# Attention scores without block diagonal keys: every score product becomes a row tile of 32 rows

## The chip, the cores and the metric

One Trainium2 chip, all 8 cores; each core runs the same program on its own 4 of the 32 sequences ("streams") and no core waits for another. The metric is device microseconds of the slowest core. Profile rows are from one profiled execution; TensorE is written PE (its weight loads PEld), VectorE DVE, ScalarE ACT, GpSimd POOL, SyncE SP.

## The reference, cut to what matters

A decoder block on `x` [32, 128, 128] with a context of the same shape. Three attentions with 16 heads of 8 features follow one another, each with its residual and a layer norm, and then a mixture of 8 experts, 2 per token:

```python
x = layernorm(x + self_attn(x))            # 4 key heads, causal, inner layer norm
x = layernorm(x + cross_attn(x, ctx))      # 16 key heads, no mask
x = layernorm(x + ffn(x))                  # rope attention (4 key heads, causal), then the experts
# in each attention
scores = einsum(q, k) * 8 ** -0.5          # per head [128 queries, 128 keys]
attn = softmax(where(causal, scores, -big))
out = einsum(attn, v)
```

Per core that is 4 streams times 3 attentions, so 12 attentions, and then the experts on 512 tokens together.

## The kernel before, in words

Work is cut into 16 steps (`ORDER`): for each of 4 streams SELF, CONTEXT (keys and values of the cross attention), CROSS and ROPE. Each step is a list of stages (A1 to E1), and the tables `ORDERS` say by hand in which order each engine takes the stages of the different steps. Every engine is in order, so a stage that waits holds up all that stand behind it in its table.

Queries and keys lie in four slots of 32 rows (`SLOT`); a head uses 26 rows of its slot: three parts of 8 features (high, low, high, so that a product in fp32r keeps its precision) and two rows that carry the row maximum. After the transposes of A3 a query tile `Qs` is [128, 512]: slot c in rows 32c to 32c+31, group g in columns 128g to 128g+127, which gives 4 x 4 = 16 heads.

The stages that the change and the prediction speak of, each with PE's part first:

- A3 transposes queries (L508, 4 matmuls), and ACT copies them out to `Qs`; for CONTEXT the result is the key tile `KC` [128, 4, 128].
- A3k (SELF and ROPE) transposes the keys of the 4 key heads into one PSUM tile (L515). ACT copies each slot into its own diagonal block of `KD` [128, 4, 128] (L757, recorded under the copy helper's L692): four copies of 32 rows. All other blocks of `KD` were zeroed by POOL at the start (L1145).
- For CROSS the block diagonal tile is `KCD` [128, 4, 4, 128] of each stream. POOL zeroes it (L1164); once ACT has written `KC`, SP issues four DMAs for each stream that move the slots to their blocks (L425). CROSS waits for `kcd_done`, and `KC` has two buffers, so ACT waits for the DMAs of two streams before.
- A4 (halves A4a and A4b) makes the natural scores, queries in rows: for each g a matmul of all 128 rows, `Qs` of group g loaded and 512 columns of `KD` or `KCD` streamed (L533), so that the zero blocks keep the four heads of a group apart. SELF and ROPE first write the causal mask into the bank with a bf16 matmul (L532). Each of a half's two products has its bank `bS[g % 2]`, and DVE takes the maximum of the bank over the keys (L863) as soon as that product is done. PE may write a bank again when its maximum is taken.
- M1 and M2 (DVE) put the maximum into the query tile `T3`, and A5 transposes that again (L542) into `Qs`.
- B1 (halves B1a, B1b) makes the transposed scores, keys in rows: for SELF and ROPE one matmul for each slot c, with `KD` block c loaded and 512 columns of `Qs` streamed (L555); for CROSS 16 matmuls of 128 columns (L559). ACT takes the exponential (L768), and POOL cuts the causal part for SELF and ROPE.
- B2 multiplies with the values in column tiles: 128 rows by 32 columns, four tiles, one for each slot (L572, L576). C1 to C3 finish the attention.

A2 adds the input bias by a matmul of only 33 rows (L487). After the attentions the experts run (L623 to L627, L673).

Of the kernel before, what the change touches and what calls it, by code (L numbers as in the profile page):

```python
# [18 lines left out]
P = 128  # L19
# [118 lines left out]
def program(nc, x, xT_in, cT_in, w_self, w_crossq, w_crosskv, w_rope, w_out, bias_in, bias_out, feat_cols, tables, ident_in,  # L138
# [9 lines left out]
    with ExitStack() as ctx:  # L148
# [48 lines left out]
        KC = [sb(f"KC{b}", [P, 4, P], F32R) for b in range(2)]  # L197
        KCD = streams("KCD", [P, 4, 4, P], F32R)
# [15 lines left out]
        KD = pair("KD", [P, 4, P], F32R)  # L214
# [70 lines left out]
        zero_kcd = sem("zero_kcd")  # L285
        kcd_done = [sem(f"kcd_done{j}") for j in range(STREAMS)]
# [111 lines left out]
        def _(sp):  # L398
# [22 lines left out]
            sp.wait_ge(zero_kcd, 1)  # L421
            for j in range(STREAMS):
                sp.wait_ge(qk_evac, level(qk_evac, step_of(CONTEXT, j)))
                for c in range(4):
                    sp.dma_start(KCD[j][slot_rows(c, SLOT), :, c, :].bitcast(F32),  # L425
                                 KC[j % 2][slot_rows(c, SLOT), :, :].bitcast(F32)).then_inc(kcd_done[j], 16)

# [6 lines left out]
        def _(pe):  # L434
# [82 lines left out]

            def A4(n, half):


                k, j, b = kind_of(n), stream_of(n), turn(n)
                if half == 0:
                    if k == CROSS:
                        pe.wait_ge(qk_evac, level(qk_evac, n))
                        pe.wait_ge(kcd_done[j], 16 * 4)
                    else:
                        pe.wait_ge(k_evac, level(k_evac, n))
                for g in (2 * half, 2 * half + 1):
                    if before(n) is not None or g >= 2:
                        pe.wait_ge(s_max, level(s_max, n, g - 1))  # L530
                    if k != CROSS:
                        mm(bS[g % 2][:, :], ident_b[:, :], mask_b[:, :, :], start=True, stop=False)  # L532
                    mm(bS[g % 2][:, :], Qs[b][:, cols(g)], KCD[j][:, g, :, :] if k == CROSS else KD[b][:, :, :],  # L533
                       start=k == CROSS, stop=True).then_inc(s_done, 1)
# [11 lines left out]
            def B1(n, cs):  # L546
# [4 lines left out]
                for c in cs:  # L551
                    if before(n) is not None or c >= 2:
                        pe.wait_ge(exp_done, level(exp_done, n, c - 1))
                    if k != CROSS:
                        mm(bT[c % 2][:, :], KD[b][:, c, :], Qs[b][:, :], start=True, stop=True).then_inc(st_done, 1)  # L555
# [692 lines left out]
```

## Time and profile before

| | |
|---|---|
| median of 3 runs | 162.53 us (161.39 to 163.54) |
| span of the profiled execution, slowest core | 159.7 us (cores 156.7 to 159.7) |
| its own time | not listed apart from the span; the median lies 2.8 us above the span |
| PE, PEld busy | 143.6 us (90%), 101.4 us (64%) |
| DVE, ACT, POOL busy | 98.0, 88.8, 69.8 us |
| attentions | about 8 to 114 us of the span |
| experts and last layer norm | about 114 to 159.7 us |

How to read it: a matmul's record is longer than the time that it keeps PE from the next one, because matmuls are pipelined. What one costs in a row of its kind is the distance from start to start, and a PE shown busy is not always a PE at its limit.

### The profile page before, as it was taken

What the parts mean: (1) busy time and instruction counts of PE and PEld (TensorE: products, weight loads), DVE (VectorE), ACT (ScalarE), POOL (GpSimd) and SP (SyncE); (2) the same over time, 40 slices, a digit from 0 to 9 for tenths busy, and PEclk for the clock granted to TensorE, in tenths of its full rate; (3) what the DMA queues carried; (4) which work ended last, traced back from release to release, by engine and by line L of the source; (5) the groups of instructions that cost most, each with busy time, mean ns of one, the idle gap of its engine ahead of it and who ended that gap; (6) DMA issues with size and microseconds to landing.
All of it is one profiled execution on the core that took longest, in us unless ns stands there. A gap on an engine that the chain in (4) does not pass through costs nothing.

```text
span 159.7 us, 2722 instructions; the slowest of 8 cores (156.7 to 159.7 us)
## 1 busy us (share of the span) xinstructions
PE 143.6 (90%) x895; PEld 101.4 (64%) x901; DVE 98.0 (61%) x320; ACT 88.8 (56%) x199; POOL 69.8 (44%) x127
## 2 busy tenths in 40 slices
PE   6987999999999899999997789898889999999950
PEld 2344655555556698888884345553678888888840
DVE  0717134778788958495577977864738632444483
ACT  0455437889688657575758867864366433212200
POOL 8999033457362410203030955456243056663311
PEclk9999559999999999999999999999999999999995
DMA  3669995020202000000000000000000000000002
GB/s 63 154 151 222 269 304 131 0 70 0 61 5 52 17 0 0 4 0 0 4 2 0 0 2 0 4 0 0 0 4 0 0 0 0 6 0 0 0 0 66
DMA packets 6793, 6.36 MB, mean 40 GB/s; under 512 B 1115, under 2 KB 6491, under 8 KB 6524
## 3 DMA queue, kind: packets, MB, share of 16 engines
q1 hardware_dynamic: 6780, 6.19, 15.2%
q8 instruction: 7, 0.11, 0.3%
q14 instruction: 6, 0.05, 0.2%
HBM read 4.88 MB, written 0.26 MB: 32 GB/s over the span
## 4 chain that ended last, share of the span: by engine, by line
PE 75%; DVE 11%; ACT 6%; issue 2%; DMA 2%; SPq 0%; POOLq 0%; POOL 0%; DVEq 0%
PE bank L673 8%; PE bank L533 7%; PE bank L576 7%; PE bank L572 6%; PE bank L623 5%; PE bank L627 5%; PE bank L555 5%; PE bank L624 5%; PE bank L480 4%; PE bank L559 4%; PE bank L532 4%; PE bank L508 3%; DVE negmax L863 3%; PE bank L601 3%; PE bank L586 3%; PE bank L542 3%
## 5 line engine op out<-in xcount | busy, mean ns | idle before, releaser
L863 DVE TENSOR_REDUCE negmax<-bank 128x4 f32<-128x512 f32 x48 | 30.9, 684 | 11.6 <-PE bank L533 11.5
L768 ACT ACTIVATE PT<-bank 128x512 f32<-128x512 f32 x48 | 26.0, 595 | 6.1 <-PE bank L555 4.3
L1098 POOL TENSOR_SCALAR_AFFINE_SELECT PT<-PT 128x512 f32<-128x512 f32 x32 | 19.6, 640 | 14.6 <-ACT PT L768 14.5
L1117 POOL TENSOR_TENSOR rs_post<-rs_post,tab 128x2 f32<-128x2 f32 x8 | 5.6, 698 | 35.5 <-DVE rs_post L939 35.5
L1026 DVE TENSOR_TENSOR G<-sg,bank 128x512 f32<-128x512 f32 x16 | 11.0, 686 | 16.4 <-PE bank L627 14.0
L812 ACT ACTIVATE sg<-bank 128x512 f32<-128x512 f32 x16 | 9.5, 596 | 18.9 <-PE bank L627 18.9
L533 PE MATMUL bank<-KD,Qs 128*128 128x512 f32 x32 | 17.5, 607 | 0.0
L692 ACT ACTIVATE Qs<-bank 128x512 fp32r<-128x512 f32 x24 | 14.2, 599 | 6.0 <-PE bank L542 4.0
L673 PEld LDWEIGHTS bank<-w_f,G 128*128 128x128 f32 x128 | 15.4, 192 | 0.6
L673 PE MATMUL bank<-w_f,G 128*128 128x128 f32 x128 | 15.4, 275 | 0.0
L623 PE MATMUL bank<-hT_hi,w_hi 128*128 128x512 f32 (+1 forms) x36 | 14.1, 391 | 0.5 <-issue 0.5
L627 PE MATMUL bank<-hT_lo,w_hi 128*128 128x512 f32 (+1 forms) x36 | 13.4, 373 | 0.0
L624 PE MATMUL bank<-hT_hi,w_lo 128*128 128x512 f32 (+1 forms) x36 | 13.3, 370 | 0.0
L692 ACT ACTIVATE OTs<-bank 128x512 f32<-128x512 f32 x12 | 7.2, 598 | 11.0 <-PE bank L572 6.5
L555 PE MATMUL bank<-Qs,KD 128*128 128x512 f32 x32 | 12.3, 464 | 0.0
L1181 POOL TENSOR_TENSOR acc<-acc,yw 128x512 f32<-128x512 f32 x5 | 6.4, 1271 | 11.6 <-DVE yw L1033 11.6
L532 PE MATMUL bank<-mask_b,ident_b 128*128 128x512 bf16 x27 | 10.8, 399 | 0.6 <-ACT KD L692 0.6
L1129 POOL TENSOR_TENSOR w_lo<-w_f,w_hi 128x512 fp32r<-128x512 f32 x8 | 10.2, 1283 | 2.3 <-ACT w_hi L692 2.3
L572 PE MATMUL bank<-PT,VC 128*32 128x128 f32 x128 | 9.8, 276 | 0.0
L542 PE MATMUL bank<-ident_r,T 128*128 128x128 f32 x48 | 6.4, 257 | 3.8 <-DVE T L875 3.8
L440 PE MATMUL bank<-idle_b 128*128 128x512 bf16 x24 | 8.2, 486 | 1.3 <-DVE idle_b L970 1.3
L692 ACT ACTIVATE KD<-bank 32x128 fp32r<-32x128 f32 x32 | 8.6, 267 | 1.1 <-PE bank L515 0.7
(151 smaller groups left out, 296.7 us busy)
## 6 DMA issues: line engine op xcount, KB each, us to landing
w_f<-w_in SPq DMA_DIRECT2D x1, 2048.0 KB, 10.5
w_f<-w_in SPq DMA_DIRECT2D x1, 1024.0 KB, 13.8
KCD<-KC SPq DMA_DIRECT2D x16, 64.0 KB, 2.3
XLT<-xT_in SPq DMA_DIRECT2D x4, 64.0 KB, 3.1
CLT<-cT_in SPq DMA_DIRECT2D x4, 64.0 KB, 3.2
XL<-x SPq DMA_DIRECT2D x4, 64.0 KB, 3.2
out<-fin SPq DMA_DIRECT2D x4, 64.0 KB, 1.6
Wout<-w_out SPq DMA_DIRECT2D x1, 192.0 KB, 3.0
```

The lines of the kernel that those rows point to most:

```text
L532: mm(bS[g % 2][:, :], ident_b[:, :], mask_b[:, :, :], start=True, stop=False)
L533: mm(bS[g % 2][:, :], Qs[b][:, cols(g)], KCD[j][:, g, :, :] if k == CROSS else KD[b][:, :, :], start=k == CROSS, stop=True).then_inc(s_don ...
L555: mm(bT[c % 2][:, :], KD[b][:, c, :], Qs[b][:, :], start=True, stop=True).then_inc(st_done, 1)
L572: t = mm(bO[slot_rows(c, SLOT), cols(g)], VC[j][:, 4 * g + c, :], PT[b][c][:, cols(g)], start=True, stop=True, tile_position=(0, SLOT * c))
L623: mm(o, w13_hi[:, c:c + P], hT_hi[:, tokens], start=True, stop=False)
L624: mm(o, w13_lo[:, c:c + P], hT_hi[:, tokens], start=False, stop=False)
L627: t = mm(o, w13_hi[:, c:c + P], hT_lo[:, tokens], start=False, stop=True)
L673: t = mm(y_of(e, j), G[(FC * e + f) % 4][:, cols(j)], w2_f[:, (e * FC + f) * P:(e * FC + f + 1) * P], start=(f == 0), stop=(f == FC - 1))
L692: return nc.scalar.activation(out_, in_, ACT.Identity if "bias" in kw else ACT.Copy, **kw)
L768: nc.scalar.activation(PT[turn(n)][c][:, :], bT[c % 2][:, :], ACT.Exp, scale=SCALE).then_inc(exp_done, 1)
L863: V.tensor_reduce(negmax[turn(n)][:, c, :], v3(bS[c % 2][:, :], P), AX.X, ALU.max, negate=True).then_inc(s_max, 1)
L1098: G_.affine_select(out=pt, in_=pt, pattern=[[0, 4], [1, P]], compare_op=ALU.is_ge, fill=0.0, base=0, channel_multiplier=-1).then_inc(causa ...
```

## The change

The keys stay as the transposes left them. SELF and ROPE have one tile `KT` [128, 128] (one copy by ACT in place of four); CROSS uses `KC`, which now has a buffer for each stream. `KD`, `KCD`, their zeroing by POOL, the 16 DMAs and the waits for them are gone. Each score product takes the 32 rows of one slot of the keys and the same rows of `Qs`, at `tile_position=(32c, 0)`.

In A4 a bank now belongs to a slot c and not to a group g: the two masks of a half come first, and then 8 matmuls of 128 columns, alternating between the two slots of the half. Both products are done at the end of the half. In B1 the number of matmuls stays, each with 32 rows in place of 128. DVE writes its maxima with a stride of four elements.

```diff
-        KC = [sb(f"KC{b}", [P, 4, P], F32R) for b in range(2)]
-        KCD = streams("KCD", [P, 4, 4, P], F32R)
+        KC = streams("KC", [P, 4, P], F32R)
-        KD = pair("KD", [P, 4, P], F32R)
+        KT = pair("KT", [P, P], F32R)
...
-            sp.wait_ge(zero_kcd, 1)
-            for j in range(STREAMS):
-                sp.wait_ge(qk_evac, level(qk_evac, step_of(CONTEXT, j)))
-                for c in range(4):
-                    sp.dma_start(KCD[j][slot_rows(c, SLOT), :, c, :].bitcast(F32),
-                                 KC[j % 2][slot_rows(c, SLOT), :, :].bitcast(F32)).then_inc(kcd_done[j], 16)
...
+            def keys(n):
+                return KC[stream_of(n)] if kind_of(n) == CROSS else KT[turn(n)]
+
             def A4(n, half):
                 k, j, b = kind_of(n), stream_of(n), turn(n)
+                pair_of = (2 * half, 2 * half + 1)
                 if half == 0:
-                    if k == CROSS:
-                        pe.wait_ge(qk_evac, level(qk_evac, n))
-                        pe.wait_ge(kcd_done[j], 16 * 4)
-                    else:
+                    pe.wait_ge(qk_evac, level(qk_evac, n))
+                    if k != CROSS:
                         pe.wait_ge(k_evac, level(k_evac, n))
-                for g in (2 * half, 2 * half + 1):
-                    if before(n) is not None or g >= 2:
-                        pe.wait_ge(s_max, level(s_max, n, g - 1))
+                for c in pair_of:
+                    if before(n) is not None or c >= 2:
+                        pe.wait_ge(s_max, level(s_max, n, c - 1))
                     if k != CROSS:
-                        mm(bS[g % 2][:, :], ident_b[:, :], mask_b[:, :, :], start=True, stop=False)
-                    mm(bS[g % 2][:, :], Qs[b][:, cols(g)], KCD[j][:, g, :, :] if k == CROSS else KD[b][:, :, :],
-                       start=k == CROSS, stop=True).then_inc(s_done, 1)
+                        mm(bS[c % 2][:, :], ident_b[:, :], mask_b[:, :, :], start=True, stop=False)
+                for g in range(4):
+                    for c in pair_of:
+                        r = slot_rows(c, SLOT)
+                        t = mm(bS[c % 2][:, cols(g)], Qs[b][r, cols(g)], keys(n)[r, g, :] if k == CROSS else keys(n)[r, :],
+                               start=k == CROSS, stop=k == CROSS or g == 3, tile_position=(SLOT * c, 0))
+                        if g == 3:
+                            t.then_inc(s_done, 1)
...
                     if k != CROSS:
-                        mm(bT[c % 2][:, :], KD[b][:, c, :], Qs[b][:, :], start=True, stop=True).then_inc(st_done, 1)
+                        r = slot_rows(c, SLOT)
+                        mm(bT[c % 2][:, :], keys(n)[r, :], Qs[b][r, :], start=True, stop=True,
+                           tile_position=(SLOT * c, 0)).then_inc(st_done, 1)
                 if k == CROSS:
                     for g in range(4):
                         for c in cs:
-                            t = mm(bT[c % 2][:, cols(g)], KCD[stream_of(n)][:, g, c, :], Qs[b][:, cols(g)], start=True, stop=True)
+                            r = slot_rows(c, SLOT)
+                            t = mm(bT[c % 2][:, cols(g)], keys(n)[r, g, :], Qs[b][r, cols(g)], start=True, stop=True,
+                                   tile_position=(SLOT * c, 0))
...
-                    for c in range(KV):
-                        t = cp(KD[turn(n)][slot_rows(c, SLOT), c, :], kT_ps[slot_rows(c, SLOT), :])
-                    t.then_inc(k_evac, 1)
+                    cp(KT[turn(n)][:, :], kT_ps).then_inc(k_evac, 1)
...
-                    V.tensor_reduce(negmax[turn(n)][:, c, :], v3(bS[c % 2][:, :], P), AX.X, ALU.max, negate=True
+                    V.tensor_reduce(negmax[turn(n)][:, :, c], v3(bS[c % 2][:, :], P), AX.X, ALU.max, negate=True
...
-                G_.memset(KD[b][:, :, :].bitcast(F32), 0.0)
-            for j in range(STREAMS):
-                t = G_.memset(KCD[j][:, :, :, :].bitcast(F32), 0.0)
-            t.then_inc(zero_kcd, 1)
```

## Rows read from the trace of the kernel before

**Rows 1.** The page: its head, and the chain that ended last, by engine.
```profile
span 159.7 us, 2722 instructions; the slowest of 8 cores (156.7 to 159.7 us)
...
PE 75%; DVE 11%; ACT 6%; issue 2%; DMA 2%; SPq 0%; POOLq 0%; POOL 0%; DVEq 0%
```

**Rows 2.** Spans of two cores, with their mean granted TensorE clock.
```profile
core 4: 159.7 us, clock 0.968
...
core 7: 156.7 us, clock 0.998
```

**Rows 3.** Stretches: busy us of PE, PEld, DVE, ACT, POOL; granted clock; DMA share, GB/s.
```profile
16.00:20.00 4.00, 3.76 (x14) 2.54 (x15) 0.73 (x5) 1.89 (x5) 0.00 (x0) 0.56 0.93 268
...
28.00:40.00 12.00, 11.66 (x66) 6.88 (x65) 9.42 (x31) 10.44 (x27) 7.02 (x13) 1.00 0.10 23
...
84.00:92.00 8.00, 5.77 (x28) 3.37 (x28) 7.09 (x22) 6.57 (x18) 4.38 (x8) 1.00 0.00 0
```

**Rows 4.** Groups of instructions by form: shapes, count, busy us, mean ns, idle before.
```profile
L863 DVE TENSOR_REDUCE negmax<-bank 128x4 f32<-128x512 f32 x48 | 30.9, 684 | 11.6 <-PE bank L533 11.5
...
L559 PEld LDWEIGHTS bank<-Qs,KCD 128*128 128x128 f32 x64 | 7.8, 191 | 1.3 <-ACT PT L768 0.7 <-ACT Qs L692 0.4
...
L692 ACT ACTIVATE KD<-bank 32x128 fp32r<-32x128 f32 x32 | 8.6, 267 | 1.1 <-PE bank L515 0.7
...
L1164 POOL MEMSET KCD<- 128x2048 f32 x4 | 7.0, 1800 | 0.0
...
L487 PEld LDWEIGHTS bank<-b_hl,ones_hl 33*128 33x128 f32 x12 | 2.4, 200 | 3.5 <-issue 3.0
...
L692 ACT ACTIVATE OnT<-bank 128x128 f32<-128x128 f32 x8 | 2.2, 278 | 0.3 <-PE bank L594 0.2
...
L576 PEld LDWEIGHTS bank<-PT,VG_self 128*32 128x32 f32 x32 | 1.0, 108 | 1.8 <-POOL PT L1098 1.1 <-issue 0.6
```

**Rows 5.** Timeline from 38 us: start, us, engine, what, count, idle before.
```profile
39.11 0.32 PE L487 MATMUL bank<-b_hl,ones_hl 33*128 33x128 f32 x1
...
39.36 0.39 PE L532 MATMUL bank<-mask_b,ident_b 128*128 128x512 bf16 x1
...
40.29 0.27 PE L594 MATMUL bank<-ident,On 128*128 128x128 f32 x1
...
40.48 0.17 PEld L576 LDWEIGHTS bank<-PT,VG_self 128*32 128x32 f32 x8 [0.29 <-issue]
40.49 1.07 PE L576 MATMUL bank<-PT,VG_self 128*32 128x512 f32 x8
```

**Rows 6.** Timeline of PE from 43 us.
```profile
43.96 0.73 PE L555 MATMUL bank<-Qs,KD 128*128 128x512 f32 x2
44.63 0.73 PE L533 MATMUL bank<-KCD,Qs 128*128 128x512 f32 x2
45.26 0.54 PE L508 MATMUL bank<-ident_r,TK 128*128 128x128 f32 x4
```

**Rows 7.** Timeline from 50.5 us: transposed cross scores, and the values behind them.
```profile
50.96 0.97 PEld L559 LDWEIGHTS bank<-Qs,KCD 128*128 128x128 f32 x8
51.00 1.07 PE L559 MATMUL bank<-Qs,KCD 128*128 128x128 f32 x8
...
55.87 2.46 PE L572 MATMUL bank<-PT,VC 128*32 128x128 f32 x32
...
58.26 0.39 PEld L508 LDWEIGHTS bank<-ident_r,T 128*128 128x128 f32 x4 [0.20 <-issue]
```

**Rows 8.** The chain that ended last, in order of time: start, us, what.
```profile
14.22 1.30 DVE negmax L863 x2
...
16.24 0.63 PE bank L542 x4
...
36.05 0.27 ACT KD L692
...
36.94 0.39 PE bank L532
...
84.31 0.27 ACT KD L692
```

More of the change, by code:

```diff
@@ L284, in program @@
         init_dve = sem("init_dve")
-        zero_kcd = sem("zero_kcd")
-        kcd_done = [sem(f"kcd_done{j}") for j in range(STREAMS)]
         b_high = sem("b_high")
@@ L745, in A3 @@
                 if k == CONTEXT:
-                    if stream_of(n) >= 2:
-                        act.wait_ge(kcd_done[stream_of(n) - 2], 16 * 4)
-                    t = cp(KC[b][:, :, :], v3(bQ[:, :], P))
+                    t = cp(KC[stream_of(n)][:, :, :], v3(bQ[:, :], P))
                 else:
```

## The prediction

> **What bounds the kernel now.** I read the chain that ended last first: three quarters of the span are PE's, DVE has 11% and ACT 6% [rows 1]. Then busy time by stretch, to see where this holds. From 28 to 40 us PE is busy for 11.66 of 12.00 us, and the single records show few gaps between its starts until about 84 us; from 84 to 92 us it is busy for only 5.77 of 8.00 us while DVE has 7.09 [rows 3]. So in the self and cross attentions what PE has to issue is the time, and in the rope attentions there is slack, since PE waits for DVE. Near the start the same holds: the chain goes through two maxima of DVE (14.22 to 15.52 us) before A5 can run at 16.24 us [rows 8]. The experts, from 114 us on, are not touched. What decides is therefore the distance from start to start on PE of the products that are exchanged, and those I read from the timeline.
>
> **The prices on PE.** At the full clock:
>
> - One mask and one score product of SELF or ROPE: two pairs lie between 39.36 and 40.29 us [rows 5], so a half of A4 takes 0.93 us, a pair 0.46, and each of its two matmuls of 512 columns 0.23.
> - A half of A4 in CROSS: 44.63 to 45.26 us, 0.63 us [rows 6]. A half of B1 in SELF or ROPE: 43.96 to 44.63 us, 0.67 us [rows 6].
> - A half of B1 in CROSS: eight loads in 0.97 us, each 0.19 us long, so one follows the other by (0.97 - 0.19) / 7 = 0.11 us [rows 4, 7]; eight make 0.90 us. The loads set the pace here.
> - A change between tile shapes: the 128-row matmul L594 starts at 40.29 and the column tiles behind it at 40.49 us [rows 5]: 0.20 us where 0.11 would do, so 0.09 us. On the way back the loads stand idle for 0.20 us with nothing that released them [rows 7], which is of the same size. L487, with 33 rows the nearest in kind to a row tile, starts 0.25 us before the next matmul [rows 5], 0.14 more than 0.11. I take 0.09 us each way, because both directions show it; ends are 0 (no 32-row tile is in the trace) and 0.14.
> - The Trainium skill says the same in a rule that speaks against this change: changing the tiling mode drains TensorE, changing the tile inside one mode does not ("TensorEngine Tiling (Array Packing)", Key Properties). The trace agrees as far as column tiles and the 33-row matmul go.
>
> Do two row tiles of different rows run beside one another? No row tile of 32 rows is in the trace. The nearest rows are the column tiles of L576: eight loads in 0.17 us, although one record is 0.108 us long, and eight products of 512 columns in 1.07 us [rows 4, 5]. They do run beside one another. The length of a load doesn't shrink with its rows: 33 rows take 200 ns, 128 rows 191 [rows 4]. So the ends for eight small products on two row tiles are four rounds of 0.11 = 0.45 us, and eight times 0.11 = 0.90 us. I take 0.45, by the column tiles.
>
> A block of eight row tile products then costs 0.09 (change) + 0.11 (its first load, which cannot run under the matmul before) + 0.45 + 0.05 (the last product) + 0.09 (change back) = 0.80 us, rounded.
>
> **The sum on PE.**
>
> - A4 of SELF and ROPE, 8 attentions with 2 halves: two masks 0.46 + 0.80 = 1.26 in place of 0.93, +0.33 each, **+5.3 us**. Before, the zero blocks let one load serve 512 columns, and it ran under the mask.
> - A4 of CROSS, 8 halves: 0.80 for 0.63, **+1.4 us**.
> - B1 of SELF and ROPE, 16 halves: two products side by side, 0.09 + 0.11 + 0.23 + 0.09 + 0.05 = 0.57 for 0.67, **-1.6 us**.
> - B1 of CROSS, 8 halves: 0.80 for 0.90, **-0.8 us**.
> - Six places in PE's table put two row tile blocks side by side with no mask between (B1a.5 A4a.7, B1a.7 A4a.9, A4a.10 B1a.9, and three in the rope steps): each saves a change each way and a load, 0.29 us, **-1.8 us**.
>
> Together +2.5 us. Of 48 blocks 42 runs remain, so 84 changes: at 0 us each the sum would be 7.6 us lower, at 0.14 us 4.2 us higher.
>
> **What lies off PE.**
>
> - *Maxima come later.* Before, DVE could start on the first bank of a half while PE made the second. Now both banks are done at the end, and A4b's two masks come ahead of any product, so PE stands at the second mask until both maxima of A4a are taken: 2 x 0.68 us [rows 4]. Where PE has less than that to do between the halves (steps 0, 9, 13 and 15 by its table; the work there is 0.9 to 1.2 us) it waits some 0.4 us with all of its queue, and ACT's exponentials wait behind. Four of these make **+1.5 us**; ends are 0 (DVE late anyway, as in the rope steps) and 3.
> - *One key copy for four.* ACT needs 4 x 0.267 = 1.07 us now and one copy of 128 x 128, 0.278 us [rows 4], after: 0.79 us less, 8 times. It counts where PE waits for it. At 36.05 us these copies are on the chain and the mask at 36.94 us is released by the last of them [rows 8]; four steps show them there (0, 5, 12 and 13, the last from 84.31 us). PE gets about 0.4 us in each, as other work of its own is then next: **-1.7 us**; ends 0 and -3.2.
> - *Slack in the rope steps.* A third of the blocks lies there; PE has 2.2 us idle in one stretch of 8 [rows 3]. I take **-0.6 us** off; ends 0 and -1.5.
> - *At nothing:* the 16 DMAs, their waits and SP's queue. No key DMA is on the chain: DMA's 2% [rows 1], 3.2 us, are the first loads. CROSS starts well after its keys have landed. SP's next work, the outputs, comes at the end. POOL's zeroing of `KCD` is 7.0 us at the start [rows 4], but POOL's next work (the residual and the first causal cut) waits for loads and exponentials that come later. Without that cover the removal would give at most 1 us. The stride of the maxima changes four elements of each row that DVE writes.
>
> The net is 2.5 + 1.5 - 1.7 - 0.6 = +1.7 us. The span of the profiled execution is 159.7 us; the median of the runs lies 2.8 us above it and I let that stand: 162.5 + 1.7 = **164.2 us**, inside 2%, which is about what a measurement of this kernel can tell from no change (3.25 us). Its own range, from the ends of the changes' price and of the other terms taken half way, is 160 to 169.
>
> **Rivals.**
>
> *Row tiles queue up (slower).* Loads, or products, of two row tiles go one after the other, so the change does not do what it says. Its place is every A4 half and the CROSS halves of B1: each takes 0.45 us more, 32 x 0.45 = 14.4, and the 16 other halves of B1 0.11 us more, 1.8. With some 2 us of it taken up by the rope steps this gives about 178 us. It decides from the point where a load of one row tile cannot start before that of the other has ended. For it speaks that loads set the pace already [rows 7] and that a load of few rows is not shorter [rows 4]; against it the column tiles [rows 5]. On this the Trainium skill stands against the rival: different tiles can load and multiply in parallel ("TensorEngine Tiling (Array Packing)", Key Properties); no row here shows it for rows.
>
> *Changes of shape are free (faster).* If going between 128 rows and 32 rows costs nothing, unlike with column tiles, the 7.6 us fall away: 156.6 us. For it: no such change is in the trace. Against it: the 33-row matmul with its 0.14 us.
>
> *The clock falls once more.* The granted clock of core 4 is 0.56 from 16 to 20 us [rows 3], half speed for a part; before the fall PE had waited for the maxima [rows 8]. Core 7 did not fall at all and its span is 3.0 us shorter [rows 2]. PE will wait longer at that place and drain more often, so the slowest core may have a second such stretch: 164.2 + 3.0 = 167 us. Against it: the column tile stretches, which drain as well, ran at full clock (L576 from 40 us, and 1.00 from 28 to 40 us) [rows 3, 5].
>
> **How the numbers follow.** Forecast 0.60 (of which 0.40 within 2%, 0.17 slower, 0.03 faster); queueing row tiles 0.20, slower; free changes 0.12, nearly all faster; the clock 0.08, nearly all slower. So faster 0.14, same 0.42, slower 0.44: the likeliest case lies within 2%, but what else can happen is mostly slower. The range goes from the free changes, 156, to 174, beyond which lies only the larger part of the queueing case.
>
> **What would show it.** A4 of SELF: from first mask to the next stage 1.26 us, with eight products 0.11 us apart in pairs, not each; 0.20 us before a first row tile load. B1 of SELF near 0.57 us. PE waiting for DVE at A4b's second mask in steps 0, 9, 13 and 15. One key copy of 0.28 us. PE's own records at the same clock in the experts. The forecast is wrong if row tile loads are 0.11 us apart throughout, if the gaps at changes are missing, or if PE's waits for maxima grow by more than 3 us: then DVE's chain, and not PE's issue, sets the attentions.

## The result and the profile after: 20 us slower, and most of it is TensorE's clock

The changed kernel takes 182.79 us in the median of 4 runs (181.82 to 185.34), the kernel before 162.56 us (161.39 to 163.54): a ratio of 1.127, 95% interval 1.121 to 1.132. The forecast was 164.2 us with a range of 156 to 174, so the time lies outside it. In the profiled executions the span goes from 159.7 to 181.2 us.

The page of the changed kernel shows the first difference in the line of the granted clock (tenths, 40 slices). Before there was one dip of three slices, worth the 0.56 of [rows 3]; now it is low from 17 to 55 us and dips three times more:

```profile
span 181.2 us, 2972 instructions; the slowest of 8 cores (170.5 to 181.2 us)
...
PEclk9998555555559996969999965999999998999996
...
PE 78%; DVE 12%; ACT 3%; issue 2%; DMA 2%; SPq 0%; POOLq 0%; POOL 0%; DVEq 0%
```

The chain by engine, against [rows 1], gives ACT 3% for 6% (one key copy in place of four), DVE 12% for 11%, PE 78% for 75%: still PE's issue. Two cores by span and mean granted clock, to be set beside [rows 2]:

```profile
core 5: 181.2 us, clock 0.841
...
core 7: 171.4 us, clock 0.903
```

Core 5 by stretches (busy us of PE, PEld, DVE, ACT, POOL; granted clock; DMA share, GB/s). A clock of 0.50 is the lower level, 1.2 of 2.4 GHz:

```profile
8.00:17.10 9.10, 7.29 (x52) 4.69 (x52) 3.69 (x12) 3.22 (x9) 0.45 (x1) 1.00 0.86 171
17.10:28.00 10.90, 10.90 (x44) 4.86 (x43) 3.51 (x10) 4.86 (x12) 2.44 (x4) 0.50 0.71 231
28.00:40.00 12.00, 12.00 (x52) 6.76 (x55) 4.42 (x14) 5.77 (x14) 3.81 (x7) 0.50 0.00 0
40.00:54.70 14.70, 14.70 (x64) 7.39 (x56) 7.00 (x26) 6.39 (x13) 3.69 (x6) 0.50 0.01 2
54.70:68.30 13.60, 12.61 (x104) 8.72 (x103) 10.73 (x38) 10.23 (x22) 6.18 (x11) 1.00 0.00 0
68.30:71.70 3.40, 3.40 (x28) 2.74 (x29) 2.13 (x12) 0.89 (x2) 0.71 (x1) 0.50 0.02 5
...
105.90:112.70 6.80, 4.92 (x19) 1.68 (x18) 4.19 (x11) 2.73 (x7) 2.82 (x3) 0.50 0.00 0
```

Read the counts: 52 matmuls lie in the 12.00 us from 28 to 40 us, where [rows 3] had 66, and 104 in the 13.60 us after 54.70 us. At half clock PE's records leave no gap there, and it still falls behind.

**What the clock costs.** The attentions end on PE at the last transpose of `h_experts`. First core 7 and then core 5 of the changed kernel, then core 7 of before, from PE's timeline (start, us, what):

```profile
127.65 0.33 PE L647 MATMUL bank<-ident,h_experts 128*128 128x128 f32 x1
```

```profile
137.19 0.33 PE L647 MATMUL bank<-ident,h_experts 128*128 128x128 f32 x1
```

```profile
113.73 0.33 PE L646 MATMUL bank<-ident,h_experts 128*128 128x128 f32 x1
```

Up to there core 7 runs 27.3 us at half clock, in five stretches, and core 5 51.2 us. So 23.9 us more at half clock cost 9.54 us: 0.40 for each. Without falls the attentions would end at 127.65 - 27.3 x 0.40 = 116.7 us, 3.0 us later than on core 7 of before, which had none. Core 4 of before ends them at 116.7 us, with 6.8 us at half clock (0.44 for each). This is an estimate: worked out in the same way, core 0 (131.26 us, 41.0 at half clock) gives 114.9 us and core 1 (128.46 us, 27.3) 117.5, so about 2 us can move between the first two terms below. The span's 21.5 us are then:

- **+3.0 us** from what PE has to do or wait for at full clock (forecast +1.7);
- **+17.5 us** from the clock: 51.2 x 0.40 = 20.5 us on the slowest core, in place of the 3.0 us before;
- +1.1 us behind the attentions (44.0 us for 42.9), where PE was granted 0.81 from 147.2 to 154.7 us.

The last point comes and goes: in several profiled executions some cores were granted 0.81 for part of the experts, which don't differ between the kernels, so below kernels are compared up to the end of the attentions.

**The prices at full clock.** PE's timeline of core 7, a SELF step and the end of a CROSS half, against [rows 5, 6]:

```profile
28.79 0.66 PE L587 MATMUL bank<-ident,OTs 128*128 128x128 f32 x4
29.38 0.50 PE L553 MATMUL bank<-Qs,KT 32*128 32x512 f32 x2
29.81 0.60 PE L524 MATMUL bank<-mask_b,ident_b 128*128 128x512 bf16 x2
30.35 0.66 PE L528 MATMUL bank<-KT,Qs 32*128 32x128 f32 x8
30.94 0.53 PE L498 MATMUL bank<-ident_r,TK 128*128 128x128 f32 x4
...
49.84 0.32 PE L477 MATMUL bank<-b_hl,ones_hl 33*128 33x128 f32 x1
50.09 0.66 PE L528 MATMUL bank<-KC,Qs 32*128 32x128 f32 x8
50.69 0.33 PE L595 MATMUL bank<-ident,On 128*128 128x128 f32 x1
```

A half of A4 in SELF takes from 29.81 to 30.94 = 1.13 us (forecast 1.26). Its eight products need 0.59 us with the change back to 128 rows. One after the other they would need 0.88 us at 0.11 us each, so two row tiles do run beside one another; in the records the two of a pair start 3 to 6 ns apart, the second pair 0.16 us behind the first, the next two 0.11 us each. The Trainium skill says that different tiles can load and multiply in parallel ("TensorEngine Tiling (Array Packing)", Key Properties); the trace agrees, now for row tiles too. A half of A4 in CROSS takes 0.60 us (50.09 to 50.69). The 0.25 us ahead of it belong to A2's matmul of 33 rows, as the same place on core 7 of before shows:

```profile
43.81 0.32 PE L487 MATMUL bank<-b_hl,ones_hl 33*128 33x128 f32 x1
44.07 0.74 PE L533 MATMUL bank<-KCD,Qs 128*128 128x512 f32 x2
44.64 0.27 PE L594 MATMUL bank<-ident,On 128*128 128x128 f32 x1
```

There the half took 0.57 us behind 0.26, so here it costs 0.03 us more. Behind a 128-row transpose (A5) the change of shape shows: in the half of step 11 0.18 + 0.59 us in place of 0.09 + 0.54, 0.14 us more. The forecast was 0.17 more at each (0.80 for 0.63).

**The waits of PE**, core 7 over the whole span (engine, line, what it waited for: us, times, longest), first before and then after:

```profile
PE bank L542 <- DVE T L875: 3.5, 3, 1.6
...
PE bank L532 <- ACT KD L692: 0.6, 2, 0.3
```

```profile
PE bank L539 <- DVE T L872: 4.8, 4, 1.6
...
PE bank L528 <- DVE negmax L860: 0.3, 1, 0.3
...
PE bank L524 <- DVE negmax L860: 0.2, 1, 0.2
```

The maxima cost PE 1.3 + 0.3 + 0.2 = 1.8 us more (forecast 1.5), the 27.3 us at half clock included; the key copies cost 0.6 us before and no longer appear. In DVE's and ACT's groups by form, on the slowest core, DVE now idles 28.7 us ahead of its maxima in place of 11.6. The banks come in pairs and late, and later still at half clock: core 7 has 22.5 us there, and core 2 of e9 below, with the same order of A4 and no fall, 21.8. The one key copy takes 278 ns in place of 4 x 267 [rows 4]:

```profile
L860 DVE TENSOR_REDUCE negmax<-bank 128x4 f32<-128x512 f32 x48 | 30.9, 687 | 28.7 <-PE bank L528 28.6
...
L693 ACT ACTIVATE KT<-bank 128x128 fp32r<-128x128 f32 x8 | 2.2, 278 | 0.9 <-PE bank L505 0.9
```

### The profile page after: what moved, and what is told of

Its sections match the earlier page's. It is cut to its first block, busy times and chain, and to the rows that moved or that the text cites. A ratio compares the mean times of both kernels' runs of the same rounds, so it can differ in the third digit from the quotient of the medians.

```text
span 181.2 us, 2972 instructions; the slowest of 8 cores (170.5 to 181.2 us)
## 1 busy us (share of the span) xinstructions
PE 164.1 (91%) x1045; PEld 110.1 (61%) x1045; DVE 97.3 (54%) x320; ACT 83.4 (46%) x175; POOL 61.5 (34%) x121
## 4 chain that ended last, share of the span: by engine, by line
PE 78%; DVE 12%; ACT 3%; issue 2%; DMA 2%; SPq 0%; POOLq 0%; POOL 0%; DVEq 0%
PE bank L528 10%; PE bank L674 7%; PE bank L573 7%; PE bank L577 7%; DVE negmax L860 6%; PE bank L524 6%; PE bank L624 5%; PE bank L553 4%; PE bank L628 4%; PE bank L470 4%; PE bank L625 4%; PE bank L498 4%; PE bank L539 3%; PE bank L587 3%; PE bank L602 3%
## 5 line engine op out<-in xcount | busy, mean ns | idle before, releaser
L860 DVE TENSOR_REDUCE negmax<-bank 128x4 f32<-128x512 f32 x48 | 30.9, 687 | 28.7 <-PE bank L528 28.6
L674 PEld LDWEIGHTS bank<-w_f,G 128*128 128x128 f32 x128 | 16.0, 199 | 0.6
L528 PEld LDWEIGHTS bank<-KT,Qs 32*128 32x128 f32 x128 | 10.7, 234 | 9.0 <-issue 9.0
L674 PE MATMUL bank<-w_f,G 128*128 128x128 f32 x128 | 16.0, 282 | 0.0
L628 PE MATMUL bank<-hT_lo,w_hi 128*128 128x512 f32 (+1 forms) x36 | 13.6, 377 | 0.0
L528 PE MATMUL bank<-KT,Qs 32*128 32x128 f32 x128 | 13.3, 336 | 0.0
L524 PE MATMUL bank<-mask_b,ident_b 128*128 128x512 bf16 x32 | 12.9, 483 | 0.4 <-DVE negmax L860 0.2
L573 PE MATMUL bank<-PT,VC 128*32 128x128 f32 x128 | 12.8, 334 | 0.0
L573 PEld LDWEIGHTS bank<-PT,VC 128*32 128x32 f32 x128 | 10.8, 135 | 1.5 <-issue 0.2
L539 PE MATMUL bank<-ident_r,T 128*128 128x128 f32 x48 | 7.0, 277 | 4.8 <-DVE T L872 4.8
L553 PE MATMUL bank<-Qs,KT 32*128 32x512 f32 x32 | 10.8, 618 | 0.1
L1126 POOL TENSOR_TENSOR w_lo<-w_f,w_hi 128x512 fp32r<-128x512 f32 x8 | 10.2, 1277 | 2.3 <-ACT w_hi L693 2.3
```

What stands on the lines that cost most here:

```text
L524: mm(bS[c % 2][:, :], ident_b[:, :], mask_b[:, :, :], start=True, stop=False)
L528: t = mm(bS[c % 2][:, cols(g)], Qs[b][r, cols(g)], keys(n)[r, g, :] if k == CROSS else keys(n)[r, :], start=k == CROSS, stop=k == CROSS or ...
L553: mm(bT[c % 2][:, :], keys(n)[r, :], Qs[b][r, :], start=True, stop=True, tile_position=(SLOT * c, 0)).then_inc(st_done, 1)
L573: t = mm(bO[slot_rows(c, SLOT), cols(g)], VC[j][:, 4 * g + c, :], PT[b][c][:, cols(g)], start=True, stop=True, tile_position=(0, SLOT * c))
L628: t = mm(o, w13_hi[:, c:c + P], hT_lo[:, tokens], start=False, stop=True)
L674: t = mm(y_of(e, j), G[(FC * e + f) % 4][:, cols(j)], w2_f[:, (e * FC + f) * P:(e * FC + f + 1) * P], start=(f == 0), stop=(f == FC - 1))
```

## The experiments

The table gives for each the median of its timed runs beside that of before on the same chip, the us at half clock up to the end of the attentions (fewest and most of the 8 cores of the profiled execution), where these lie, and the end of the attentions without falls: measured where a core had none (m), otherwise that of the core with the fewest, less 0.40 us for each us at half clock (an estimate, with about 2 us open).

| kernel | median, us | before, us | half clock, us | where, us | end without falls |
|---|---|---|---|---|---|
| before | 162.56 | | 0 to 6.8 | 16 to 23, two at 90 | 113.7 m |
| after | 182.79 | 162.56 | 27.3 to 51.2 | 17 to 82, 96 to 113 | 116.7 |
| e1_full_rows | 181.95 | 163.83 | 3.4 to 17.1 | 16 to 32, 98 to 107, one at 119 | 124.1 |
| e2_natural_only | 182.33 | 163.83 | 10.2 to 37.6 | 16 to 46, 53 to 76, 98 to 114 | 121.3 |
| e3_transposed_only | 166.91 | 163.83 | 0 to 10.3 | 16 to 26, 51 to 65, 90 to 96 | 113.3 m |
| e4_rows_64 | 184.43 | 163.83 | 24.0 to 54.7 | 17 to 41, 50 to 79, 94 to 130 | 118.7 |
| e5_small_row_tiles | 177.42 | 161.61 | 6.8 to 17.0 | 18 to 23, 54 to 63, 91 to 108 | 124.9 |
| e5c_small_full_rows | 165.62 | 161.61 | 0 to 10.3 | 16 to 27, 92 to 98 | 116.2 m |
| e6_after_filled | 173.71 | 161.61 | 13.6 to 27.3 | 46 to 70, 91 to 97, 108 to 121 | 117.6 |
| e7_before_filled | 158.75 | 161.61 | 0 | none | 113.8 m |
| e8_merged_filled | 177.90 | 161.64 | 13.7 to 37.7 | 38 to 82, 93 to 104, 112 to 127 | 120.3 |
| e9_full_rows_filled | 172.42 | 161.64 | 0 on six, 6.8 on two | 55 to 62 | 123.9 m |
| e10_rows_64_filled | 172.34 | 161.64 | 6.8 to 30.8 | 45 to 73, 109 to 124 | 119.2 |
| e11_small_row_tiles_filled | 173.06 | 161.64 | 0 on six, 6.8 on two | 54 to 61 | 124.9 m |
| e12_selfrope_filled | 172.07 | 161.63 | 10.3 to 17.1 | 86 to 119, one at 37 | 118.6 |
| e13_cross_filled | 163.63 | 161.63 | 6.8 to 13.7 | 50 to 69 | 114.1 |
| e14_cross_padded | 173.89 | 161.63 | 3.4 to 20.5 | 45 to 73, 92 to 99, 111 to 122 | 120.9 |

### The parts of the change, one at a time

**e2_natural_only** puts the new A4 alone into the kernel before, with its block diagonal tiles kept:

```diff
...
-                    mm(bS[g % 2][:, :], Qs[b][:, cols(g)], KCD[j][:, g, :, :] if k == CROSS else KD[b][:, :, :],
-                       start=k == CROSS, stop=True).then_inc(s_done, 1)
+                for g in range(4):
+                    for p in pair_of:
+                        c = slot_at(p)
+                        r = slot_rows(c, SLOT)
+                        t = mm(bS[p % 2][:, cols(g)], Qs[b][r, cols(g)], KCD[j][r, g, c, :] if k == CROSS else KD[b][r, c, :],
+                               start=k == CROSS, stop=k == CROSS or g == 3, tile_position=(SLOT * c, 0))
...
```

> As the run with full rows, but each of the eight products of A4 uses the 32 rows of its slot, as a row tile; B1, key copies and DMAs as before. Prices at full clock by the prediction: +5.3 and +1.4 us on PE, +1.5 for late maxima: 170 to 171 us if the clock holds. Row tile theory and change of shape theory: the clock falls in the same stretches as in the changed kernel, for about half as long (24 of its 48 blocks), mean 0.91 to 0.95, 175 to 179 us. Wait theory: clock as in the run with full rows.

**e1_full_rows** has the same order and the same waits, but its products take all 128 rows of the block diagonal tiles, so that nothing changes shape (against e2):

```diff
-                        r = slot_rows(c, SLOT)
+                        r = slice(0, P)
...
-                               start=k == CROSS, stop=k == CROSS or g == 3, tile_position=(SLOT * c, 0))
+                               start=k == CROSS, stop=k == CROSS or g == 3)
```

> The kernel before with the changed order of A4 alone: masks first, then eight products of 128 columns that alternate between two slots, both banks done at the end. All products keep 128 rows on the block diagonal keys, so there is no row tile and no new change of shape; B1, the key copies and the DMAs are as before. Theory that the row tiles make the granted clock fall, and theory that the changes of shape do: the mean clock of every core stays at 0.96 or more; PE pays 0.90 + 0.46 for 0.93 in 16 halves and 0.90 for 0.63 in 8, 9 us, and 1.5 us for the late maxima, so about 172 us. Theory that the longer waits for the maxima make it fall: clock 0.85 to 0.91 as in the changed kernel, and 182 us or more.

**e3_transposed_only** has row tiles in B1 alone:

```diff
-                        mm(bT[c % 2][:, :], KD[b][:, c, :], Qs[b][:, :], start=True, stop=True).then_inc(st_done, 1)
+                        p, c = c, slot_at(c)
+                        r = slot_rows(c, SLOT)
+                        mm(bT[p % 2][:, :], KD[b][r, c, :], Qs[b][r, :], start=True, stop=True, tile_position=(SLOT * c, 0)).then_inc(st_done, 1)
...
```

> The kernel before with row tiles of 32 rows in B1 alone; A4 as before, block diagonal keys kept for it. Prices at full clock: -1.6 and -0.8 us, 160 us if the clock holds. Row tile theory and change of shape theory: the clock falls more often than before, mean 0.91 to 0.95, 165 to 168 us. Wait theory: A4's maxima come as before, so the clock stays at 0.97 and the time is 160 to 162 us.

**e4_rows_64** has 64-row tiles in both products, on the block diagonal keys, so that the second slot of a tile meets zeros; the slot order 0, 2, 1, 3 lets the two tiles of a pair use rows 0 to 63 and 64 to 127:

```diff
+            return (0, 2, 1, 3)[p]
...
+                        r = slice(64 * (c // 2), 64 * (c // 2) + 64)
...
+                               start=k == CROSS, stop=k == CROSS or g == 3, tile_position=(64 * (c // 2), 0))
...
```

> Row tiles of 64 rows in A4 and B1 on the block diagonal keys: the slots are taken in the order 0, 2, 1, 3, so that the two products side by side use rows 0 to 63 and 64 to 127 and fill the array; the other slot in those rows is multiplied with zeros. Number, order and alternation of products, the changes of shape and the late maxima are those of the changed kernel; the four key copies and the DMAs are those of before. At full clock 166 us (the changed kernel's sum without the gain of one key copy). Row tile theory (rows that stand idle make the clock fall): mean clock 0.95 or more and 165 to 168 us. Change of shape theory and wait theory: clock 0.84 to 0.91 as in the changed kernel, 183 to 186 us.

Without falls, e2 ends its attentions 7.6 us after before (forecast 5.3 + 1.4 + 1.5 = 8.2), e3 0.4 us ahead (forecast 2.4 ahead), e1 10.4 us after. The prices of A4 are near what was written. But the attentions of e2 really end at 125.4 to 135.3 us and those of e1 at 125.5 to 131.3: time is lost at half clock in both. Core 0 of e1, in stretches (columns as above):

```profile
8.00:17.50 9.50, 7.25 (x46) 4.97 (x46) 3.88 (x14) 4.49 (x14) 7.89 (x15) 1.00 0.78 172
17.50:31.10 13.60, 13.60 (x54) 8.56 (x52) 3.50 (x10) 5.51 (x12) 2.45 (x4) 0.50 0.61 198
31.10:102.80 71.70, 66.55 (x548) 54.39 (x550) 48.84 (x168) 48.19 (x113) 24.38 (x45) 1.00 0.05 12
102.80:106.20 3.40, 3.32 (x13) 0.99 (x13) 1.02 (x6) 2.16 (x4) 0.00 (x0) 0.50 0.00 0
```

So a long stretch at the start comes with the new order, with or without row tiles: 10.2 us or more on seven of eight cores in e1, e2 and e4, where before and e3, in the old order, have 3.4 to 10.2 us on five and three. And e1 has nothing between 32 and 98 us, where e2 (four cores), e4 and after (all eight) fall. The next runs take the start and the later falls apart.

### Changes of shape alone, and PE's waits filled

**e5_small_row_tiles** puts a row tile product of 8 columns ahead of each of the 48 blocks of before; the block overwrites its result. **e5c_small_full_rows** is the control with 128 rows:

```diff
+                    if g == 2 * half:
+                        small = KCD[j][0:SLOT, 0, 0, 0:8] if k == CROSS else KD[b][0:SLOT, 0, 0:8]
+                        mm(bS[g % 2][:, 0:8], Qs[b][0:SLOT, 0:P], small, start=True, stop=True, tile_position=(0, 0))
...
```

> The kernel before with one small extra product ahead of each of the 48 halves of A4 and B1: 32 rows by 8 columns, a row tile, written to the bank that the half overwrites. Its result is not used; all other products keep 128 rows. So it adds two changes of shape to each half, and next to no time in row tiles; the maxima come as before. Change of shape theory: half clock in the middle of the attentions (40 to 80 us) on most cores, 20 us or more of it on the slowest core, where the kernel before has at most 6.8; with 0.3 to 0.4 us for each of the 48 small products at full clock, 180 us or more. Theory that it needs the late maxima: half clock as before, at most 10 us, and 163.8 + 48 x 0.3 less what hides in the rope steps = 174 to 178 us.

> Control of the run with small row tiles: the same 48 small extra products of 8 columns, but with 128 rows, so without a change of shape. Each costs one load, 0.11 us, and little more: 163.8 + 48 x 0.11 = 169 us. Change of shape theory: clock as before, half clock at most 10 us on the slowest core and none from 40 to 80 us on most cores. Theory that any extra load in PE's stream lowers the clock: as the run with small row tiles.

**e6_after_filled** and **e7_before_filled** are after and before with 8 idle bf16 matmuls of 128 rows ahead of A5.0 and 7 ahead of A5.13, in the places where PE waits longest for the maxima:

```diff
-A3k.1 A5.0
+A3k.1 warm.100 warm.101 warm.102 warm.103 warm.104 warm.105 warm.106 warm.107 A5.0
...
-A2.15 A5.13
+A2.15 warm.108 warm.109 warm.110 warm.111 warm.112 warm.113 warm.114 A5.13
```

> The changed kernel with extra bf16 matmuls of 128 rows and 512 columns on zeros at two places where PE waits for the maxima: 8 ahead of A5 of step 0, 7 ahead of A5 of step 13 (their results are overwritten). Wait theory for the start: the stretch at half clock that begins at 17 us on every core is gone, and so is the one at 100 us; what is left are the falls in the middle: half clock 10 to 20 us, 170 to 175 us. Change of shape theory for the start too: it falls some us later all the same, half clock as in the changed kernel (27 to 51 us), 180 to 184 us.

> The kernel before with the same 15 extra matmuls at the same two places. Wait theory: none of the falls of the kernel before (at 16 to 18 us or at 90 us) is left, every core has the span that its one core without a fall has, 157 us, and the time is 2 to 3 us shorter than before, 160 to 161 us. If the falls do not hang on these waits: same time within 1 us, or 1 us more for the extra matmuls.

*The start.* In the changed kernel core 5 waits for DVE in front of A5, as core 4 of before did [rows 8], and the clock falls at 17.1 us, just behind it (PE's timeline):

```profile
14.33 0.28 PE L505 MATMUL bank<-ident_r,T 128*128 128x128 f32 x1
16.21 0.53 PE L539 MATMUL bank<-ident_r,T 128*128 128x128 f32 x4 [1.61 <-DVE T L872]
```

Core 4 of the filled before has idle products in that wait, and A5 starts no later than in [rows 8]:

```profile
14.61 1.90 PE L440 MATMUL bank<-idle_b 128*128 128x512 bf16 x7
16.24 0.57 PE L542 MATMUL bank<-ident_r,T 128*128 128x128 f32 x4
```

No core of that kernel falls at all up to the end of the attentions in the profiled execution. Its ratio to before is 0.982 (0.980 to 0.984), 2.9 us less: it beats both kernels. Three of its four runs lie at 158.60 to 158.76 us; the fourth took 164.96, with one core at 163.2 us and the other seven at 157.0 or less. The start stretch of after goes too. Core 5 of e6, in stretches:

```profile
17.00:28.00 11.00, 11.00 (x75) 6.04 (x73) 5.79 (x20) 8.10 (x19) 3.47 (x6) 1.00 0.69 229
28.00:45.70 17.70, 17.28 (x128) 10.24 (x127) 13.09 (x45) 13.22 (x29) 9.77 (x18) 1.00 0.01 2
...
52.50:59.40 6.90, 6.90 (x46) 5.46 (x47) 3.98 (x15) 2.75 (x6) 1.30 (x3) 0.51 0.01 2
110.60:120.80 10.20, 9.79 (x33) 3.63 (x33) 3.98 (x16) 3.96 (x9) 4.68 (x9) 0.50 0.00 0
```

75 matmuls lie between 17 and 28 us, where after had 44. Of the 20 us about 9 come back (173.71 us for 182.79): so much hung on the waits at the start, and in part at the second place. But falls stay from 46 us on, although PE was busy for 17.28 of the 17.70 us ahead of them.

*The changes.* e5's medians and falls mix price and clock, so the price is taken from its filled form, next.

### What brings the falls that stay

The next four have the same 15 idle matmuls. **e8_merged_filled** moves five stages of after so that fewer runs of row tiles are left (37 for 42), as here:

```diff
-B1b.5 A2.9 A4b.7
+A2.9 B1b.5 A4b.7
```

> The filled changed kernel with PE's table reordered at five places between steps 7 and 11, so that row tile halves of A4 and B1 that stood one stage apart now stand side by side: 37 runs of row tiles in place of 42, ten changes of shape fewer, the same products. Change of shape theory: 1.5 us less at full clock, and less half clock from 45 to 100 us (0 to 14 us on most cores where the filled changed kernel has 10 to 17): 168 to 171 us. Theory that the row tiles themselves lower the clock, however they are joined: the same half clock, 172 to 174 us.

**e9_full_rows_filled**, **e10_rows_64_filled** and **e11_small_row_tiles_filled** are e1, e4 and e5 with that one edit of the order.

> The run with full rows and A4's changed order, with the 15 extra matmuls at A5 of steps 0 and 13. No row tile and no new change of shape. Both theories: half clock at most 3.4 us on any core, attentions done at about 124 us (the value without falls), 170 us. If late maxima make falls by themselves elsewhere: half clock as in the run with full rows, 17 us, 176 us.

> The run with row tiles of 64 rows that fill the array two by two, with the same 15 extra matmuls. Change of shape theory: falls in the middle as in the filled changed kernel, 14 to 27 us of half clock, 172 to 177 us. Theory that idle rows lower the clock: next to none (0 to 7 us), 166 to 168 us.

> The run with 48 small row tiles in the kernel before, with the same 15 extra matmuls. The products that count keep 128 rows, so what is left is the changes of shape alone. Change of shape theory: half clock of 7 to 17 us after 45 us on most cores, 174 to 177 us. Theory that it needs products in row tiles: no half clock, as in the filled kernel before, attentions done at 125 us, 171 us.

*Fewer changes of shape don't help.* e8 has fewer runs and more half clock than e6 (13.7 to 37.7 us), against what was expected.

*The new order alone and changes of shape alone each bring a short fall on some cores.* e9 has the order and no change; e11 changes shape 96 times, more often than after (84), in the old order. In both six cores don't fall, and two do for 6.8 us between 54 and 62 us; e5, the unfilled form of e11, falls there on four cores. In before, e5c and e7 no core falls between 27 and 90 us. Two of eight is no firm count: in the other execution of e9 and of e11 six cores have spans (169.0 to 170.7 and 169.3 to 171.9 us) near those of the two that fell here (170.0 and 170.1; 170.6 and 170.8).

From e11 the price of a change follows as well. It ends the attentions at 124.9 us, the control e5c at 116.2: 8.7 us for 96 changes, **0.09 us each** on average, as forecast, with whatever the load of the small tile adds. The Trainium skill says that a change of the tiling mode drains TensorE ("TensorEngine Tiling (Array Packing)", Key Properties); the runs agree, with that number.

*Row tile products, with the order and the changes that come with them, bring more.* e6, with 32-row tiles in both products, falls on all eight cores, for 13.6 to 27.3 us. e10, with 64-row tiles, falls on all eight too, but for only 6.8 us on four of them (6.8 to 30.8): this lies between its two expectations. Two limits remain. No run has the new order and the changes together with 128-row products, so it is not shown that those two would not be enough; e3, with row tiles in B1 and the old order, falls between 51 and 65 us on four cores, as e5 does with changes alone. And row tiles are not enough by themselves: in e6 all those of SELF, from 11 to 44 us, run at full clock on all eight cores.

### One kind of attention at a time

**e12_selfrope_filled** has row tiles in SELF and ROPE alone, **e13_cross_filled** in CROSS alone, both in the filled before; the new branch is that of e2, and in B1 that of e3 (the condition of e12 is shown; e13 has the opposite one):

```diff
+                if k != CROSS:
+                    pair_of = (2 * half, 2 * half + 1)
...
+                    return
```

**e14_cross_padded** is e6 with a full-row bf16 matmul ahead of each bank of A4 in CROSS, which the products overwrite:

```diff
+                    else:
+                        mm(bS[c % 2][:, :], idle_b[:, 0:P], idle_b[:, :], start=True, stop=True)
```

> Row tiles of 32 rows in SELF and ROPE alone, CROSS with full rows as before, on block diagonal keys; the 15 extra matmuls at A5 of steps 0 and 13. If the falls between 45 and 100 us come from CROSS's row tiles, which lie there: no half clock in that stretch, at most 10 us after 100 us, attentions done at 117 to 120 us, 163 to 166 us. If any row tile product brings its share: 7 to 14 us of half clock, some of it from 45 to 100 us, 166 to 169 us.

> Row tiles of 32 rows in CROSS alone, SELF and ROPE with full rows as before, on block diagonal keys; the same 15 extra matmuls. If CROSS's row tiles bring the falls: 7 to 17 us of half clock between 45 and 100 us on most cores and none after 100 us; at full clock the prices are +1.4 and -0.8 us, so 114 to 115 us for the attentions without falls, and 162 to 166 us in all. If it needs both: none on most cores, 160 us.

> The filled changed kernel, and in CROSS a bf16 matmul of 128 rows and 512 columns on zeros ahead of the row tiles in each bank of A4, where SELF and ROPE have the mask; the row tiles overwrite it. It is 16 extra matmuls, 16 x 0.23 = 3.7 us on PE at full clock, and no row tile less. If other full-row work in the same steps keeps the clock up: half clock between 45 and 100 us 0 to 4 us on most cores (7 to 17 in the filled changed kernel) and about the same time, 172 to 174 us. If the row tiles lower it whatever stands beside them: the same half clock, and 176 to 178 us.

In CROSS and ROPE the falls go where the row tiles are. Core 0 of e13 in stretches:

```profile
46.00:50.10 4.10, 3.61 (x34) 2.65 (x31) 3.51 (x18) 2.45 (x6) 1.46 (x3) 1.00 0.25 64
50.10:56.90 6.80, 6.54 (x40) 5.18 (x42) 4.01 (x15) 3.21 (x7) 1.76 (x4) 0.50 0.00 0
```

and core 0 of e7, whose products there have 128 rows, over the same stretches:

```profile
46.00:50.10 4.10, 3.74 (x26) 2.73 (x25) 3.38 (x17) 2.44 (x5) 1.43 (x3) 1.00 0.25 64
50.10:56.90 6.80, 6.51 (x62) 5.83 (x63) 4.46 (x17) 4.58 (x10) 1.79 (x4) 1.00 0.00 0
```

Up to 50.10 us the two do much the same: PE is idle for 0.49 and 0.36 of 4.10 us, DMA moves the same. Then e13 gets half the clock and has 40 matmuls in 6.80 us, e7 62 at full clock. On all eight cores of e13 every fall lies between 50 and 69 us, within the CROSS steps (scores from 42 to 80 us), and in its other execution all eight cores are longer again than those of e7 (159.7 to 161.6 us for 156.7 to 157.0 in the profiled ones). With row tiles in SELF and ROPE alone it is the other way round. Core 4 of e12:

```profile
45.00:86.80 41.80, 39.60 (x340) 31.53 (x342) 29.10 (x108) 28.77 (x66) 9.13 (x21) 1.00 0.03 8
86.80:97.00 10.20, 9.63 (x46) 5.29 (x47) 5.34 (x15) 4.56 (x13) 5.87 (x9) 0.50 0.00 0
97.00:110.70 13.70, 11.61 (x92) 6.33 (x89) 8.63 (x25) 8.50 (x20) 4.88 (x8) 1.00 0.01 2
110.70:117.50 6.80, 6.80 (x25) 2.55 (x18) 2.63 (x11) 3.48 (x9) 3.43 (x7) 0.50 0.00 0
```

Full clock through the CROSS steps on every core, then falls in the rope steps on every core, 10.2 to 17.1 us in all and more than either expectation. The SELF steps, which have row tiles too, show one fall, on core 5 (37 to 44 us). So CROSS's row tiles cost next to nothing in prices (114.1 us without falls against 113.8), and yet e13 takes 163.63 us where e7 takes 158.75: nearly all of it is the clock. Against the kernel before, which has falls of its own, its ratio is 1.012 (1.008 to 1.017). In e14 the added full-row matmuls don't bring the clock back: the falls between 45 and 73 us stay on all cores (3.4 to 17.1 us; e6 has 6.8 to 13.7 there).

**What stays open:** what about the converted attentions lowers the clock. Changes of shape alone and the new order alone bring less; whether the two together would do, or it takes a property of the row tile products, is not separated, as e12 and e13 have all three. By its records PE is busy as long as with 128 rows, but a record is longer than the time that a matmul keeps PE, so pauses of 0.1 us don't show. Half clock was not brought about in a stream of row tiles by itself, with nothing else around. How long a fall lasts also differs between the cores of one execution, which run the same program.

## Why the prediction was wrong, step by step

- **What bounds the kernel** held: PE's issue still sets the attentions, with 78% of the chain for 75% (DVE 12% for 11%, ACT 3% for 6%).
- **The step that failed is the last rival, "The clock falls once more", and with it the forecast, which let the clock stay.** It named the place, PE's wait for the maxima at the start. But it allowed one more stretch of 3.0 us and a chance of 0.08. Measured: 51.2 us at half clock on the slowest core and 27.3 on the least affected, about 17.5 of the 20.5 us by which the attentions end later. Two things were missed. The first stretch ran to 28 us on five cores and to 55 on two, where it was 6.8 us long at most before; why it lasts so long is not shown. And the reason given against more falls, that column tiles drain as well and kept the full clock [rows 3, 5], did not carry over to the new products: e13 falls in the CROSS steps and e12 in the rope steps, where each has them.
- **Two row tiles side by side**: right. Eight products in four rounds, 0.16 us to the second and 0.11 to the others; the rival of queueing row tiles (178 us) is refuted, although its time happens to lie nearer to the result.
- **A change of shape, 0.09 us**: right, 8.7 us for 96 changes. The rival of free changes falls with it.
- **A4**: near in SELF, 1.13 us for 1.26. In CROSS oversized, 0.03 to 0.14 us more for 0.17: the 0.63 us of before came from one row, and other places have 0.54 to 0.62. In the runs e2's +7.6 us stand against 8.2 with the late maxima.
- **B1**: mis-sized, 0.4 us gained for 2.4. The 0.67 us of a half in SELF and ROPE came from one row, in front of a CROSS product [rows 6]. Other places show less. Core 7 of before, PE's timeline:

```profile
34.87 0.27 PE L465 MATMUL bank<-ident,H 128*128 128x128 f32 x1
34.90 0.71 PE L555 MATMUL bank<-Qs,KD 128*128 128x512 f32 x2
35.45 0.45 PE L508 MATMUL bank<-ident_r,TK 128*128 128x128 f32 x4
```

Core 6 of e3, at the same place:

```profile
34.70 0.27 PE L468 MATMUL bank<-ident,H 128*128 128x128 f32 x1
34.90 0.50 PE L560 MATMUL bank<-Qs,KD 32*128 32x512 f32 x2
35.33 0.54 PE L511 MATMUL bank<-ident_r,TK 128*128 128x128 f32 x4
```

From the transpose to the next stage this is 0.58 us before and 0.63 with row tiles: no gain.

- **Late maxima**: right in size, 1.8 us for 1.5, but by luck: 1.3 us of it appear at A5, and only 0.2 us, where the forecast had all of it, at the mask.
- **Key copy, neighbours and rope slack**: not taken apart. Together e2 and e3 make 7.6 - 0.4 = +7.2 us and after +3.0, so these three gave some 4.2 us back (forecast 1.7 + 1.8 + 0.6 = 4.1, where the 1.8 is 6 x 0.29 = 1.74); with 2 us open in such estimates the agreement proves little. Of the 1.7 us for the key copy the waits show 0.6.
- **The DMAs and POOL at nothing**: nothing in the waits or the chain speaks against it.

By this reckoning of the prices alone the forecast would have been 1.3 us off, which is within the 2 us left open and owes something to errors in both directions (B1 and A4).

## What to carry to other kernels

Price a new shape of matmul not only by its distance from start to start but also at the granted clock that it runs under: here, on eight cores, the clock took about 17 us and the prices about 3. Where PE waits for another engine and a fall of the clock stands just behind, idle full-row products in that wait can be worth more than a change of the work: 15 of them took 2.9 us off the kernel before. A price read from one row may hold a wait of the next instruction, so take it from several places.

## What the runs showed of the hardware that was not expected

- The granted clock fell to half behind stretches of row tile products in which PE's records leave few gaps (e6: 17.28 of 17.70 us busy ahead of the fall; e10, 64 rows: 16.52 of 17.50; e13: 3.61 of 4.10 us, against 3.74 in e7 without a fall). The Trainium skill puts falls of the clock down to pauses of PE between its matmuls ("TensorE: Matmul & The Clock Gate", HAM oscillation — how this bites in real kernels). The start stretch agrees, as it goes when the wait is filled; ahead of the falls around the row tiles of e13 the records show hardly more of a pause than where there was no fall.
- The same program on eight cores had between 27.3 and 51.2 us at half clock in one execution, and cores 2 and 5 fell within 0.2 us of one another each time.
- Half clock cost 0.40 us for each us spent in it between cores 5 and 7, not 0.50; between cores 0 and 7 it was 0.26 (3.61 us for 13.7), in before 0.44. That PE is not the limit all the time would explain it, but was not tested.
